# Finding the relation of most edges in the bodies of the first gather pass

## The chip, the cores and the metric

The kernel runs on one core of a Trainium2 chip. The metric is device time in microseconds (us) of one execution, compared by the median of several runs. All times below are of the kernel before the change.

## The reference

Four graph layers run over 3125 nodes with 128 features and 100000 edges that are sorted by destination. Before layers 0, 1, 2 and 3 the nodes are normalised over their features and rectified, and each layer's result is added to `x`. Cut to what matters here:

```python
h = relu(layernorm(x))
x = x + L0(h)     # 8 relations from edge_type_8, weighted sums per destination and relation, 4 bases
x = x + L1(relu(layernorm(x)))   # weighted mean over the incoming edges, one matrix
x = x + L2(relu(layernorm(x)))   # twice: mean per destination and relation, 10 relations, one matrix each
x = x + L3(relu(layernorm(x)))   # mean over incoming edges, root matrix, row norm
# the relation of an edge in L2:
edge_type = argmax(edge_attr_42[:, 16:-16], axis=1)      # 10 numbers for each edge, first maximum wins
```

The counts of edges by destination and by these 10 relations are the divisors of L2's means. The kernel already takes them in its first pass over the edges, beside L0.

## The kernel before

**Tiles and passes.** An edge tile is 128 edges, one on each partition. There are NT = 784 tiles, two to a group, so NG = 392 groups; 16 groups make a body, and a ring has 8 groups. Five passes follow each other: pass 0 (L0; it also counts edges by relation and writes an adjacency matrix to DRAM), pass 1 (L1, dense, from that matrix), passes 2 and 3 (L2's two halves, gathers again) and pass 4, which is folded into pass 3.

**A gather pass.** GpSimd (POOL) issues one indirect DMA for each tile, which fetches 128 rows of the node table into one of 16 ring slots (`pool_fast`, L543). VectorE (DVE) builds one-hot matrices three groups ahead (`dve_build`, L1330 to L1363), TensorE (PE) multiplies them with the gathered rows (`pe_group`, L957 to L986), DVE adds the result into a window of a ring of sums (`dve_add`, L1376), and ScalarE (ACT) places the adjacency piece (L689) and copies the indices of the pair of groups 8 further on into `stage` (`act_stage_pair`, L696). POOL waits for that copy before every fourth gather. So the loop is gather, PE, ACT's copy, next gather, with a ring of 16 gathers between. In one turn of a body DVE runs one build and one add. In certain turns it also closes a block of nodes: turn 5 copies sums (`take`, L620 and L623), turn 7 folds (L1400, L1403), turns 11 and 13 combine and normalise. At turns 0, 4, 8 and 12 DVE loads four ring places into registers (`loads`, L660). The order on each engine is the order in which the code is written; a Python loop unrolls a body, and 23 bodies of pass 0 are one hardware loop (L1574).

**The preparation.** SyncE (SP) issues the loads of all inputs in the order of lines L515 to L528; the edge logits (3920 KB) are issued fourth from last, and the wait `loaded` covers the others. DVE then works alone: it normalises `x` in five batches of five blocks (`dve_stats`: L1271 statistics, L1275, then the wait for ACT's square root of the variance L631, then L1278 and L1279), computes local destinations and a flag that says whether the fast path applies (L1816 to L1860), finds the 10 relations of all edges (`dve_relations`, L1316 to L1320), and computes the fast path's own keys (`dve_fast`, L1608 to L1640). ACT, PE and SP wait for the end of that (`fast_ready`); POOL starts its first 16 gathers as soon as the flag is known, and can't go on until ACT has copied the next indices.

**The relations.** `dve_relations` is five instructions over all 784 tiles: the maximum of each edge's 10 logits (L1316), the comparison of logits and maximum as bf16 (L1317), the product with 10, 9, ..., 1 (L1318), the maximum of that (L1319), and 10 minus it (L1320), in `type10`. In pass 0 `type10` is read by the build of `t_oh` (L1333), eight tiles at a time, and in pass 2 for its key. The logits lie in SBUF over the columns which pass 0's one-hot matrices and pass 1's adjacency pieces use later.

Of the kernel before, what the change touches and what calls it, by code (L numbers as in the profile page):

```python
# [15 lines left out]
BF16 = mybir.dt.bfloat16  # L16
# [3 lines left out]
ALU = mybir.AluOpType  # L20
# [3 lines left out]
P = 128  # L24
# [34 lines left out]
EXTRA = 8  # L59
FLUSHES = 5  # L60
# [10 lines left out]
def graph_layers(nc, x_in, src_in, dst_in, base_in, type8_in, logit_in, w_in, comp_in, bases_in,  # L71
# [24 lines left out]
    assert NB % PIECE == 0 and PAD_DST - N >= NB * WIN  # L96

# [7 lines left out]
    with ctx:  # L105
# [95 lines left out]
        aT = carve(CHUNK)  # L201
        pieces = carve(PIECES * PIECE * CHUNK).rearrange("p (s b n) -> p s b n", s=PIECES, n=CHUNK)
# [28 lines left out]
        logits = carve(NT * R2).rearrange("p (t r) -> p t r", r=R2)  # L231
# [8 lines left out]

        basis = work[:, 0:NBASES * F].rearrange("p (b f) -> p b f", f=F)
        eq = carve(NT * R2 // 2).bitcast(BF16).rearrange("p (t r) -> p t r", r=R2)
# [76 lines left out]
        logits_loaded = sem("logits_loaded")  # L319
        mixed = sem("mixed")  # L320
# [105 lines left out]
        def sp_pass0(sp):  # L426
            for r in range(HEAD // RING):
                sp_flush_ring(sp, r, r % 2)

            def body(j):  # L430
                sp_flush_ring(sp, 2 * j + 2, 0)
                sp_flush_ring(sp, 2 * j + 3, 1)

            early = PIECES if EARLY_CHUNK else 0
            with sp.Fori(0, NB - 2 - early) as j:
                body(j)
            for j in range(NB - 2 - early, NB - 2):

                if EARLY_CHUNK:
                    sp_load_chunk(sp, 0, True, [j - (NB - 2 - early)])  # L440
                body(j)
            sp_flush_ring(sp, ITER - 1, 0)
# [823 lines left out]
        def dve_stats(dve, n, batch):  # L1266
# [9 lines left out]
            last.then_inc(stats_ready, 1)  # L1276
            dve.wait_ge(std_ready, n * NBATCH + batch + 1)
# [35 lines left out]
        def dve_relations(dve):  # L1313
            dve.wait_ge(logits_loaded, 16)

            link(dve.tensor_reduce(top, logits, X, ALU.max))  # L1316
            link(dve.tensor_tensor(eq, logits, top.unsqueeze(2).broadcast_to([P, NT, R2]), ALU.is_equal))  # L1317
            link(dve.tensor_tensor(eq, eq, down[:, :].unsqueeze(1).broadcast_to([P, NT, R2]), ALU.mult))  # L1318
            link(dve.tensor_reduce(type10[:, 0:NT], eq, X, ALU.max))  # L1319
            link(dve.tensor_scalar(type10[:, 0:NT], type10[:, 0:NT], -1.0, float(R2), ALU.mult, ALU.add))  # L1320
# [207 lines left out]
        def dve_gather_pass(dve, k):  # L1528
# [18 lines left out]
            def turns(g, n, b=None):  # L1547
                places = [None] * n
                for u in range(n):
                    if u % AT_ONCE == 0:  # L1550
                        places[u:u + AT_ONCE] = loads(ring_row, g + u, AT_ONCE, mybir.EngineType.DVE,
                                                      SLOTS * P - 1)
# [21 lines left out]
            with dve.Fori(int(k == 3), NB - 2) as j:  # L1574
                turns(BODY * j + HEAD, BODY, j)
# [206 lines left out]
        def dve_general(dve):  # L1782
            norms = roots = 0
            for k in range(PASSES):

                for batch in range(NBATCH):
                    if k:
                        for b in range(batch * BATCH, (batch + 1) * BATCH):
                            dve_combine(dve, k - 1, b, norms)
                        dve.wait_ge(tr_used, (k - 1) * NB + (batch + 1) * BATCH)  # L1790
                    if k and k != 3:
                        dve_stats(dve, norms, batch)
                norms += k != 3
# [11 lines left out]
        def _(dve):  # L1805
# [7 lines left out]
            for batch in range(NBATCH):  # L1813
                dve_stats(dve, 0, batch)
            dve.wait_ge(loaded, 16 * LOADS)
# [47 lines left out]
            dve_relations(dve)  # L1863
# [5 lines left out]
            with dve.Else():  # L1869
                step[0] = steps  # L1870
                dve.wait_ge(pool_prep, POOL_PREP)
# [64 lines left out]
```

## Time and profile before

| what | value |
|---|---|
| median of 3 runs | 3352.47 us (3348.93 to 3355.3) |
| the profiled execution: its own time, its span | 3356.0 us, 3354.2 us |
| POOL busy | 2302.1 us, 69% of the span |
| PE busy, weight loads | 2472.6 us (74%), 1786.4 us (53%) |
| DVE busy, ACT busy | 2066.2 us (62%), 1552.4 us (46%) |
| L543, indirect gathers | 2352 instructions, mean 974 ns |
| L1316 to L1320 | 40.80 to 70.71 us from the span's start |

Busy shares are means over stages that have different limits, so the stages have to be read apart. In the slices of 84 us the first shows DVE at 0.7 and PE at 0.0, the next eleven PE at 0.8 to 0.9 and POOL at 0.7: that is the preparation, then pass 0. A timeline row gives the start, the length of the group of instructions in it, the engine, the line, the operation, the tile written and those read, the shapes and the count; in square brackets stands the idle time before it and what ended it. "issue" there means that the profile shows nothing that the engine waited for.

### The profile page before, as it was taken

How to read it: one execution, taken by the hardware profiler on the slowest of the kernel's cores; microseconds unless marked ns; L12 is line 12 of the kernel's file. 1: busy time of each engine (PE TensorE's matmuls, PEld its weight loads, DVE VectorE, ACT ScalarE, POOL GpSimd, SP SyncE). 2: the span in 40 equal slices, each digit the busy share in tenths (PEclk: the TensorE clock that was granted, in tenths of full speed). 3: DMA queues.
4: the chain of work that ended last, by engine and by line, in shares of the span. 5: the costliest groups of instructions: out<-in, count | busy, mean ns of one | idle time of the engine just before them, and what ended most of it. 6: DMA issues, size and time to landing. Idle time of an engine off the chain costs nothing.

```text
span 3354.2 us, 70172 instructions
## 1 busy us (share of the span) xinstructions
PE 2472.6 (74%) x11593; PEld 1786.4 (53%) x11641; DVE 2066.2 (62%) x7308; ACT 1552.4 (46%) x4317; POOL 2302.1 (69%) x2379
## 2 busy tenths in 40 slices
PE   0899999999999997766666666665766666666666
PEld 0666666666666444555555555553544445444443
DVE  7777777777777335666666656564455555555556
ACT  1666666566566215666666666661222222222221
POOL 4677777777777006777777777774777777777771
PEclk9999999999999995666677777775676766766676
DMA  3456655665677862212112121211211122221111
GB/s 124 87 109 110 109 112 110 109 111 108 124 140 141 238 209 56 54 52 53 53 52 53 53 53 52 53 53 47 53 52 52 52 52 52 52 52 52 52 53 29
DMA packets 278996, 271.09 MB, mean 81 GB/s; under 512 B 203798, under 2 KB 220704, under 8 KB 278816
## 3 DMA queue, kind: packets, MB, share of 16 engines
q0 software_dynamic: 75264, 154.29, 21.2%
q1 hardware_dynamic: 203680, 116.24, 14.2%
q8 instruction: 16, 0.26, 0.0%
q14 instruction: 36, 0.29, 0.0%
HBM read 203.75 MB, written 66.61 MB: 81 GB/s over the span
## 4 chain that ended last, share of the span: by engine, by line
PE 33%; POOL 19%; issue 18%; DMA 11%; DVE 9%; ACT 4%; ACTq 3%; DVEq 2%; SPq 0%; POOLq 0%; PEldq 0%
POOL work L543 19%; PE bank L981 11%; DMA work<-node_table,stage 10%; PE bank L957 10%; PE bank L1022 4%; PE bank L1162 4%; DVE agg L1429 3%; ACT agg L671 2%; PE bank L1018 1%; ACTq L660 1%; PE bank L986 1%; PE bank L964 1%; PE bank L1086 1%; ACT stage L696 1%; DMA adjacency_weights<-agg 1%
## 5 line engine op out<-in xcount | busy, mean ns | idle before, releaser
L543 POOL DMA_INDIRECT work<-node_table,stage x2352 | 2291.2, 974 | 979.9 <-issue 829.2
L957 PE MATMUL bank<-work 128*128 128x140 f32 (+1 forms) x4704 | 1152.5, 366 | 677.2 <-DMA work<-node_table,stage 333.6
L957 PEld LDWEIGHTS bank<-work 128*128 128x128 f32 x4704 | 838.2, 237 | 935.6 <-DMA work<-node_table,stage 328.6
L981 PE MATMUL bank<-agg 128*128 128x350 f32 (+1 forms) x2352 | 815.2, 459 | 0.0
L671 ACT ACTIVATE agg<-iota,agg 128x128 f32<-128x128 f32 x1580 | 540.3, 390 | 222.9 <-issue 182.5
L1376 DVE TENSOR_TENSOR agg<-agg,bank 128x140 f32 (+1 forms) x1176 | 338.9, 288 | 492.4 <-PE bank L957 442.8
L1344 DVE TENSOR_SCALAR work<-iota,key 128x140 f32<-128x140 f32 x1580 | 410.2, 301 | 307.8 <-issue 225.9
L689 ACT ACTIVATE agg<-bank 128x350 f32 x784 | 371.1, 473 | 478.3 <-PE bank L986 235.9
L981 PEld LDWEIGHTS bank<-agg 128*128 128x128 f32 (+1 forms) x2352 | 366.2, 169 | 118.0 <-issue 5.1
L681 ACT ACTIVATE agg<-agg,cols 128x256 f32<-128x256 f32 (+1 forms) x790 | 401.6, 508 | 29.5
L1360 DVE TENSOR_SCALAR agg<-iota,agg,weight 128x350 f32<-128x350 f32 x790 | 341.4, 473 | 81.5 <-PE bank L986 80.1
L696 ACT ACTIVATE stage<-src 128x4 int32 (+1 forms) x588 | 115.4, 196 | 576.0 <-PE bank L957 576.0
L1342 DVE TENSOR_SCALAR work<-iota,key,weight 128x112 f32<-128x112 f32 x790 | 239.5, 355 | 132.6 <-issue 118.8
L1429 DVE SCALAR_TENSOR_TENSOR agg<-bank,inv,agg 128x128 f32<-128x128 f32 (+1 forms) x500 | 175.3, 351 | 67.0 <-DVE agg L1429 0.2
L1363 DVE TENSOR_SCALAR agg<-iota_h,agg 128x350 bf16<-128x350 f16 x790 | 214.9, 313 | 0.0
L1022 PE MATMUL bank<-wts,agg 128*128 128x128 f32 (+1 forms) x1000 | 203.5, 392 | 5.8 <-ACT hT L711 4.2
L1022 PEld LDWEIGHTS bank<-wts,agg 128*128 128x128 f32 (+1 forms) x1000 | 199.2, 302 | 9.6 <-issue 6.1
L986 PEld LDWEIGHTS bank<-agg,ident 128*128 128x128 f32 x782 | 146.6, 190 | 92.5 <-issue 16.2
L1086 PE MATMUL bank<-agg 128*128 128x512 bf16 (+1 forms) x457 | 146.0, 433 | 16.7 <-DVE hb L1474 10.3
L1162 PE MATMUL bank<-agg,hb 128*128 128x512 f32 (+3 forms) x350 | 145.3, 565 | 6.1 <-ACT agg L857 6.1
L986 PE MATMUL bank<-agg,ident 128*128 x782 | 119.8, 241 | 1.4 <-ACT agg L689 1.4
L717 ACT ACTIVATE cols<-f_mv,cols 128x1 f32<-128x1 f32 (+1 forms) x75 | 21.8, 290 | 212.7 <-DVE f_mv L1443 212.7
(167 smaller groups left out, 1501.2 us busy)
## 6 DMA issues: line engine op xcount, KB each, us to landing
adjacency_weights<-agg SPq DMA_DIRECT2D x245, 240.0 KB
agg<-adjacency_weights SPq DMA_DIRECT2D x30, 1280.0 KB, 6.6
work<-node_table,stage POOLq DMA_INDIRECT x2352
agg<-in_logits SPq DMA_DIRECT2D x1, 3920.0 KB, 15.1
node_table<-work SPq DMA_DIRECT2D x48, 64.0 KB
out<-x SPq DMA_DIRECT2D x6, 256.0 KB
node_table<-hb SPq DMA_DIRECT2D x4, 320.0 KB
agg<-adjacency_weights SPq DMA_DIRECT2D x5, 132.5 KB, 2.7
```

Of the source, the lines that this page charges most:

```text
L543: return pool.indirect_dma_start(dst, None, table, bass.IndirectOffsetOnAxis(ap=index, axis=0))
L671: act.activation(dist[:, j, :], iota[:, 0:P], ACT.Abs, bias=neglo[:, bass.ds(GT * g + j, 1)]).then_inc(dist_ready, 1)
L681: act.activation(lo, dist[:, :, :], ACT.Relu, bias=ones, scale=-1.0).then_inc(lo_ready, 1)
L689: act.activation(to, bank[2 + u % BANKS][:, 0:NB * WIN].rearrange("p (b n) -> p b n", n=WIN), ACT.Copy).then_inc(placed, 1)
L957: last = pe.matmul(ps[:, 0:n], msg[:, s, :], oh[:, s % (OHRING * GT), 0:n], start=(j == 0), stop=(j == GT - 1))
L981: last = pe.matmul(pa, lo, a, start=(j == 0), stop=(j == GT - 1 and carry is None))
L986: last = pe.matmul(first, ident[:, :], abuf[:, :, before, bass.ds(carry, 1)], start=False, stop=True)
L1022: last = pe.matmul(bank[5 + r // 4][0:m, (r % 4) * F:(r % 4 + 1) * F], S[:, r, 0:m], wts[:, r, :], start=True, stop=True)
L1162: last = pe.matmul(bank[0][:, 0:w], hb[0:m, a, :], pieces[0:m, p, i, 0:w], start=(a == 0), stop=(a == NB - 1))
L1344: last = dve.tensor_scalar(o, iota[:, 0:n], key[:, c], None, ALU.is_equal)
L1360: last = dve.tensor_scalar(a_oh_w[:, s, :], iota[:, 0:NB * WIN], akey[:, c], weight[:, c], ALU.is_equal, ALU.mult)
L1376: dve.tensor_tensor(win, win, ps[:, 0:slices * WIN].rearrange("p (r n) -> p r n", n=WIN), ALU.add).then_inc(acc_done, 1)
```

## The change

The relations are no longer found for all 784 tiles in the preparation. `dve_relations` now takes a first tile, a number of tiles and one of the five steps. The preparation runs the five steps over the first 104 tiles; then each of the first 17 bodies of pass 0 runs them for 40 more tiles, one step each ahead of turns 0, 2, 4, 8 and 10 on DVE (104 + 17 x 40 = 784). A step waits for the one before it by a new semaphore, `type_step`. For this the 23 bodies become two hardware loops, of 17 and of 6. The logits move to the last columns of the adjacency pieces, and SP waits for the last step of the last of the 17 bodies before it loads the first adjacency piece of pass 1, in the 19th body. Besides, the first norm's `dve_stats` is split: the statistics of batch b + 1 now run on DVE ahead of `dve_scales` (the former L1278 and L1279) of batch b.

```diff
+FIRST_TILES, BODY_TILES = 104, 40
...
+    REL_BODIES = (NT - FIRST_TILES) // BODY_TILES
...
         col[0] = col_prep
-        logits = carve(NT * R2).rearrange("p (t r) -> p t r", r=R2)
...
+        col[0] = max(col[0], col_pieces)
+        best = carve(FIRST_TILES)
+        eq = carve(FIRST_TILES * R2 // 2, BF16).rearrange("p (t r) -> p t r", r=R2)
+        col[0] = col_pieces + PIECES * PIECE * CHUNK - NT * R2
+        logits = carve(NT * R2).rearrange("p (t r) -> p t r", r=R2)
...
                 if EARLY_CHUNK:
+                    sp.wait_ge(type_step, 5 * (REL_BODIES + 1))
                     sp_load_chunk(sp, 0, True, [j - (NB - 2 - early)])
...
             last.then_inc(stats_ready, 1)
+
+        def dve_scales(dve, n, batch):
+            b0 = batch * BATCH
             dve.wait_ge(std_ready, n * NBATCH + batch + 1)
             link(dve.reciprocal(rstd[:, b0:b0 + BATCH], rstd[:, b0:b0 + BATCH]))
...
-        def dve_relations(dve):
+        def dve_relations(dve, t0, n, j, i):
+            def done(ins):
+                ins.then_inc(type_step, 1)
+            at = bass.ds(t0, n)
+            if i:
+                dve.wait_ge(type_step, 5 * j + i)
+            if i == 0:
+                done(dve.tensor_reduce(best[:, 0:n], logits[:, at, :], X, ALU.max))
+            elif i == 1:
+                done(dve.tensor_tensor(eq[:, 0:n, :], logits[:, at, :],
+                                       best[:, 0:n].unsqueeze(2).broadcast_to([P, n, R2]), ALU.is_equal))
+            elif i == 2:
+                done(dve.tensor_tensor(eq[:, 0:n, :], eq[:, 0:n, :],
+                                       down[:, :].unsqueeze(1).broadcast_to([P, n, R2]), ALU.mult))
+            elif i == 3:
+                done(dve.tensor_reduce(type10[:, at], eq[:, 0:n, :], X, ALU.max))
+            else:
+                done(dve.tensor_scalar(type10[:, at], type10[:, at], -1.0, float(R2), ALU.mult, ALU.add))
+                dve.wait_ge(type_step, 5 * j + 5)
+
+        def dve_all_relations(dve):
             dve.wait_ge(logits_loaded, 16)
-            link(dve.tensor_reduce(top, logits, X, ALU.max))
...
+            for i in range(5):
+                dve_relations(dve, 0, FIRST_TILES, 0, i)
...
-            def turns(g, n, b=None):
+            def turns(g, n, b=None, relations=False):
                 places = [None] * n
                 for u in range(n):
+                    if relations and u in (0, 2, 4, 8, 10):
+                        dve_relations(dve, BODY_TILES * b + FIRST_TILES, BODY_TILES, b + 1,
+                                      (0, 2, 4, 8, 10).index(u))
...
-            with dve.Fori(int(k == 3), NB - 2) as j:
+            first = int(k == 3)
+            if k == 0:
+                with dve.Fori(0, REL_BODIES) as j:
+                    turns(BODY * j + HEAD, BODY, j, True)
+                first = REL_BODIES
+            with dve.Fori(first, NB - 2) as j:
                 turns(BODY * j + HEAD, BODY, j)
...
             for batch in range(NBATCH):
                 dve_stats(dve, 0, batch)
+                if batch:
+                    dve_scales(dve, 0, batch - 1)
+                dve.wait_ge(stats_ready, batch + 1)
+            dve_scales(dve, 0, NBATCH - 1)
             dve.wait_ge(loaded, 16 * LOADS)
```

What the change moves is on VectorE alone; the other engines' programs keep their order. The names in the rows below are those of SBUF tensors; `agg` holds everything that is carved out of it (logits, one-hot matrices, the ring), `work` the gathered rows and their one-hot matrices. First VectorE at the end of the preparation, before:

```order
L1862 TENSOR_SCALAR down<-iota 128x10
L1316 TENSOR_REDUCE agg<-agg 128x784
L1317 TENSOR_TENSOR agg<-agg 128x7840
L1318 TENSOR_TENSOR agg<-agg,down 128x7840
L1319 TENSOR_REDUCE type<-agg 128x784
L1320 TENSOR_SCALAR type<-type 128x784
L1865 TENSOR_LOAD flag
```

The same place on VectorE in the changed kernel:

```order
L1915 TENSOR_SCALAR down<-iota 128x10
L1338 TENSOR_REDUCE agg<-agg 128x104
L1340 TENSOR_TENSOR agg<-agg 128x1040
L1343 TENSOR_TENSOR agg<-agg,down 128x1040
L1346 TENSOR_REDUCE type<-agg 128x104
L1348 TENSOR_SCALAR type<-type 128x104
L1918 TENSOR_LOAD flag
```

The five instructions stay where they were, over 104 tiles in place of 784. Now VectorE at the head of a body of pass 0 in the loop, before:

```order
L1574 UNCONDITIONAL_BRANCH
L1574 ISA
L660 TENSOR_LOAD ring_row
L660 ISA x8
L1337 REGISTER_ALU
L1342 ISA
L1342 TENSOR_SCALAR work<-iota,key,weight 128x112
```

The head of the first of the two loops on VectorE in the changed kernel:

```order
L1619 UNCONDITIONAL_BRANCH
L1619 ISA
L1338 REGISTER_ALU
L1338 TENSOR_REDUCE agg<-agg 128x40
L672 ISA
L672 TENSOR_LOAD ring_row
L672 ISA x8
L1377 REGISTER_ALU
L1382 ISA
L1382 TENSOR_SCALAR work<-iota,key,weight 128x112
```

The first step now stands between the branch and the register loads. VectorE from the add of turn 1 to the build of turn 2 in the changed loop, where only the two rows of L1336 and L1340 are new:

```order
L1416 ISA
L1416 TENSOR_TENSOR agg<-agg,bank 128x9x14
L1336 ISA
L1340 TENSOR_TENSOR agg<-agg 128x400
L1382 ISA
L1382 TENSOR_SCALAR work<-iota,key,weight 128x112
```

The comparison stands between an add and the next build, with two inputs in SBUF; the product and the second maximum stand likewise ahead of turns 4 and 8, the last step ahead of turn 10.

## Rows read from the trace of the kernel before

**Rows 1.** The page: the chain that ended last, shares of the span by engine.

```profile
PE 33%; POOL 19%; issue 18%; DMA 11%; DVE 9%; ACT 4%; ACTq 3%; DVEq 2%; SPq 0%; POOLq 0%; PEldq 0%
```

**Rows 2.** Timeline of DVE, from the flag to the first turn of pass 0.

```profile
40.80 8.32 DVE L1316 TENSOR_REDUCE agg<-agg 128x784 f32<-128x7840 f32 x1
49.15 8.32 DVE L1317 TENSOR_TENSOR agg<-agg 128x7840 bf16<-128x7840 f32 x1
57.51 4.24 DVE L1318 TENSOR_TENSOR agg<-agg,down 128x7840 bf16<-128x7840 bf16 x1
61.79 8.32 DVE L1319 TENSOR_REDUCE type<-agg 128x784 f32<-128x7840 bf16 x1
70.14 0.57 DVE L1320 TENSOR_SCALAR type<-type 128x784 f32<-128x784 f32 x1
...
73.41 0.57 DVE L1616 TENSOR_SCALAR agg<-src 128x784 int32<-128x784 int32 x1
...
82.01 0.28 DVE L1330 TENSOR_TENSOR n_oh<-iota,local 128x112 bf16<-128x112 f32 x1 [0.75 <-PEq L1183]
```

**Rows 3.** Timeline of POOL, the first gathers.

```profile
42.95 1.11 POOL L543 DMA_INDIRECT work<-node_table,stage  x1 [31.19 <-ACT stage L881]
...
49.37 8.92 POOL L543 DMA_INDIRECT work<-node_table,stage  x1 [0.30 <-issue]
58.59 3.97 POOL L543 DMA_INDIRECT work<-node_table,stage  x1 [0.30 <-issue]
62.87 0.94 POOL L543 DMA_INDIRECT work<-node_table,stage  x1 [0.30 <-issue]
...
73.23 0.96 POOL L543 DMA_INDIRECT work<-node_table,stage  x1 [0.30 <-issue]
93.11 0.94 POOL L543 DMA_INDIRECT work<-node_table,stage  x1 [18.92 <-ACT stage L696]
...
107.31 0.95 POOL L543 DMA_INDIRECT work<-node_table,stage  x1 [0.30 <-issue]
...
124.33 0.95 POOL L543 DMA_INDIRECT work<-node_table,stage  x1 [6.05 <-ACT stage L696]
```

**Rows 4.** Timeline of all engines: ACT's first copy of indices in pass 0.

```profile
92.10 0.19 ACT L696 ACTIVATE stage<-src 128x4 int32<-128x4 int32 x1
```

**Rows 5.** Stretch of one body of pass 0: busy us of each engine (instructions), clock, DMA share, GB/s.

```profile
124.00:165.00 41.00, 38.69 (x218) 28.74 (x216) 30.37 (x103) 26.66 (x76) 31.23 (x32) 1.00 0.60 115
```

**Rows 6.** Waits of POOL, 124 to 1094 us: total us, times, longest.

```profile
POOL work L543 <- issue: 210.0, 689, 0.3
POOL work L543 <- ACT stage L696: 26.2, 59, 6.0
```

**Rows 7.** Waits of DVE, 124 to 1094 us.

```profile
DVE work L1342 <- issue: 114.1, 84, 2.0
DVE agg L1360 <- PE bank L986: 76.6, 130, 2.1
DVE agg L1376 <- PE bank L964: 42.9, 34, 1.9
DVE work L1342 <- PE bank L964: 9.9, 11, 1.0
```

**Rows 8.** Timeline of ACT and of POOL in a body: a copy of indices, the gather that reads them.

```profile
298.77 0.18 ACT L696 ACTIVATE stage<-src 128x4 int32 x1
...
305.31 1.04 POOL L543 DMA_INDIRECT work<-node_table,stage  x1 [0.30 <-issue]
```

**Rows 9.** Timeline of DVE: end of the first norm, and one maximum over 784 columns.

```profile
20.33 0.19 DVE L1278 RECIPROCAL rstd<-rstd 128x5 f32<-128x5 f32 x1 [0.83 <-ACT rstd L631]
...
25.39 0.57 DVE L1816 CAST agg<-agg 128x784 f32<-128x784 int32 x1 [1.99 <-DMA cols<-in_alpha]
...
34.42 0.97 DVE L1840 TENSOR_REDUCE checks<-agg 128x1 f32<-128x784 f32 x1
```

**Rows 10.** Timeline of all engines, 70 to 165 us: short two-input operations on DVE.

```profile
105.50 6.67 DVE L1308 SCALAR_TENSOR_TENSOR wts<-work,comp,wts 128x128 f32<-128x128 f32 x24
```

More of the change, by code:

```diff
@@ L96, in graph_layers @@
     assert NB % PIECE == 0 and PAD_DST - N >= NB * WIN
+    REL_BODIES = (NT - FIRST_TILES) // BODY_TILES
+    assert FIRST_TILES + REL_BODIES * BODY_TILES == NT and REL_BODIES <= NB - 2 - PIECES
+    assert FIRST_TILES >= GT * (HEAD + BODY + LAG + HALF) and BODY_TILES >= GT * BODY and BODY_TILES <= FIRST_TILES
     def rows(b):
@@ L201, in graph_layers @@
         aT = carve(CHUNK)
+        col_pieces = col[0]
         pieces = carve(PIECES * PIECE * CHUNK).rearrange("p (s b n) -> p s b n", s=PIECES, n=CHUNK)
@@ L239, in graph_layers @@
         top = carve(NT)
+        col[0] = max(col[0], col_pieces)
[3 more added lines that the diff above has]
+        logits = carve(NT * R2).rearrange("p (t r) -> p t r", r=R2)
         basis = work[:, 0:NBASES * F].rearrange("p (b f) -> p b f", f=F)
-        eq = carve(NT * R2 // 2).bitcast(BF16).rearrange("p (t r) -> p t r", r=R2)
         counts = agg[0:R2, R0 * N:(R0 + 1) * N]
@@ L319, in graph_layers @@
         logits_loaded = sem("logits_loaded")
+        type_step = sem("type_step")
         mixed = sem("mixed")
@@ L1311, in dve_mix, with dve_left_relations @@
             dve.sem_inc(mixed, 1)
-        def dve_relations(dve):
-            dve.wait_ge(logits_loaded, 16)
-            link(dve.tensor_reduce(top, logits, X, ALU.max))
[L1317 to L1320, printed above, removed]
+        def dve_relations(dve, t0, n, j, i):
[18 more added lines that the diff above has]
+        def dve_all_relations(dve):
+            dve.wait_ge(logits_loaded, 16)
+            for i in range(5):
+                dve_relations(dve, 0, FIRST_TILES, 0, i)
+        def dve_left_relations(dve):
+            with dve.Fori(0, REL_BODIES) as j:
+                for i in range(5):
+                    dve_relations(dve, BODY_TILES * j + FIRST_TILES, BODY_TILES, j + 1, i)
         def dve_build(dve, k, g, slot):
@@ L1573, in dve_gather_pass @@
                 turns(HEAD, BODY, 0)
-            with dve.Fori(int(k == 3), NB - 2) as j:
+            first = int(k == 3)
+            if k == 0:
+                with dve.Fori(0, REL_BODIES) as j:
+                    turns(BODY * j + HEAD, BODY, j, True)
+                first = REL_BODIES
+            with dve.Fori(first, NB - 2) as j:
                 turns(BODY * j + HEAD, BODY, j)
@@ L1792, in dve_general @@
                         dve_stats(dve, norms, batch)
+                        dve_scales(dve, norms, batch)
                 norms += k != 3
@@ L1862, in _ @@
             link(dve.tensor_scalar(down[:, :], iota[:, 0:R2], -1.0, float(R2), ALU.mult, ALU.add))
-            dve_relations(dve)
+            dve_all_relations(dve)
             dve.wait_ge(flag_ok, 1)
@@ L1870, in _ @@
                 step[0] = steps
+                dve_left_relations(dve)
                 dve.wait_ge(pool_prep, POOL_PREP)
```

## The prediction

> **What bounds the kernel now.** I read the chain that ended last first, then the stretches, then timelines of the two places that the change touches. The chain has no single owner: PE 33%, POOL 19%, DMA 11%, DVE 9% [rows 1]. So each stage has to be asked by itself.
>
> In the preparation DVE alone works. The five relation steps run from 40.80 to 70.71 us, 29.9 us without a gap over 0.04, and the fast path's keys follow until the first turn of pass 0 at 82.01 [rows 2]. POOL is ahead of all this: it starts its 16 ring slots at 42.95, issues the last at 73.23, and then sits idle for 18.92 us until ACT copies the next indices at 92.10 [rows 3, 4]. That copy stands behind PE's first groups, these behind DVE's first build. So DVE's preparation sets the start of the pass, and POOL has time to spare.
>
> In pass 0 itself the roles change. A stretch of 41.00 us holds 32 gathers, which is one body [rows 5]. POOL's gaps are the usual 0.30 us in 689 cases. The gaps that ACT's copy ended are 26.2 us in 59 cases; less the 6.05 at 124.33 [rows 3] these are 20.2 us in 58, 0.35 each, hardly over the usual [rows 6]. These are 748 gathers in 970 us, 1.297 us each and 41.5 us for the 32 of a body, where 0.95 + 0.30 would give 40.0. POOL is thus the bound of the pass, and ACT's copy comes in good time: the indices copied at 298.77 are used at 305.31, 6.4 us after the copy ends [rows 8]. DVE is not the bound: it is busy for 30.4 of the 41 us [rows 5], and its waits that PE ended come to 76.6 + 42.9 + 9.9 = 129.4 us between 124 and 1094 us [rows 7], in 970 / 41.5 = 23.4 bodies, 5.5 us in each. Another 114.1 us, 4.9 a body, are gaps ahead of L1342 that no event ended, at loop heads and register loads.
>
> **The preparation gets shorter.** L1316 needs 8.32 us for 7840 columns [rows 2], a maximum over 784 columns 0.97 [rows 9]. That is 1.042 ns a column and 0.15 us fixed. From the same fixed part L1318 has (4.24 - 0.15) / 7840 = 0.522 ns, L1320 (0.57 - 0.15) / 784 = 0.536. Over 104 tiles the steps are 1.24, 1.24, 0.69, 1.24 and 0.21 us, with four gaps of 0.03 together 4.74. They end at 45.54, and what followed 70.71 follows this: 25.2 us earlier. I take 25.2 for the path. PE, ACT and SP wait for the same end of the preparation and move with it.
>
> POOL must be ready then too. Its 16 gathers would take 16 x 1.25 = 20 us from 42.95, if two of them were not 8.92 and 3.97 us long: those ran while L1317 and L1318 did and ended 0.82 and 0.81 us after them [rows 2, 3]. With these steps at 1.24 and 0.69 us the stretching shrinks to about 0.5 us. The keys of L1608 to L1640 now meet about seven gathers. I charge up to 3 us, and POOL is free near 66.5; ACT's copy comes at 92.10 - 25.2 = 66.9. POOL still waits a little. What is late at the next place is covered by its gap of 6.05 us [rows 3]. The other direction, gathers that slow the keys: L1616 took 0.57 us beside the gather at 73.23, which is what L1320 took [rows 2, 3]. A cost of zero is one end; a whole gather's 0.94 us for each of the seven, 6.6, the other. I take 0.5, since L1616 is such a case itself.
>
> **Each of 17 bodies gets longer on DVE.** For 40 tiles the steps are 0.57, 0.57, 0.36, 0.57 and 0.17 us, 2.24 in all, one ahead of each of turns 0, 2, 4, 8 and 10. Register work and the waits on `type_step` come on top; each of them waits for a step at least two turns old, but for the last, which waits for itself. I charge that to nothing, since the 5.5 us of waits for PE cover 2.24 and as much again. What is queued behind an added step is the build and the add of its turn, and PE waits for these. A step of 0.57 us is short against the 6.4 us by which ACT's copy is early, so what PE loses does not reach POOL. If the cover were gone, the price would be 17 x 2.24 = 38 us.
>
> **What the steps do to POOL** is the open term. While L1317 ran, with two inputs in SBUF, no gather ended: the one begun at 49.37 came 0.82 us after its end [rows 2, 3]. Against that, the 24 operations of L1308 with two SBUF inputs, each about 0.3 us long, from 105.50 to 112.17, left the gathers alone: that at 107.31 took 0.95 [rows 3, 10]. The two long steps in a body are between these in length. One end is nothing. The other: both catch a gather right at their start, which then lasts 0.57 + 0.82 - 0.94 = 0.45 us and 0.36 + 0.82 - 0.94 = 0.24 us longer, 0.69 a body, 11.7 in 17. A gather starts every 1.25 us, so one falls into a step of 0.57 with chance 0.46 and loses half of it less 0.13, and into the 0.36 with 0.29. That is 0.08 to 0.13 a body. I take 0.13, in all 2.2 us, nearer the short operations. The maxima cost POOL nothing, as L1319 did (the gather at 62.87 within it took 0.94) [rows 3].
>
> The Trainium skill has a rule here (SBUF — State Buffer, Who interferes with whom): a vector operation with two SBUF inputs holds up GpSimd's reads, but by inference not its writing of DMA descriptors. By that the added comparisons and products cost POOL nothing. The gather of 8.92 us speaks against the inference, the row of L1308 for it.
>
> **What costs nothing.** The first norm: its batches wait 0.83 us for ACT's roots, four of which vanish (3.3 us). But DVE then waits for the input loads until 25.39, now 1.99 us [rows 9]; that wait grows by what the norm saves. The cover is the loads; without it 3.3 us would be gained. SP's new wait for 90 steps: the last is done in turn 10 of the 17th body, and SP asks in the 19th. The second loop is one more loop head on DVE, under the 2.0 us of the longest unexplained gap [rows 7], once. Passes 1 to 3 run the same code, later or sooner as a whole.
>
> **The sum.** -25.2 + 0.5 + 2.2 = -22.5 us. The profiled execution took 3356.0 us (span 3354.2), 3.5 above the median; it would become 3333.5. The median of 3352.47 becomes 3330.0.
>
> **The rivals.**
> - *The comparisons block POOL in every body* as L1317 did: 11.7 in place of 2.2 us, 3339.5. For it speaks the gather of 8.92 us, against it that the turns' phase against the gathers would have to be the worst in every body. 0.15.
> - *They never block it*: 2.2 us less, 3327.8. For it L1308, against it L1317. This is the rule of the Trainium skill named above. 0.2.
> - *The first ring becomes the bound*: if the first 16 gathers still ended at 74.2, only POOL's idle 18.9 us could be won, and the time would be 3352.5 - 18.9 + 2.2 = 3335.8. Against it: 11 us of those gathers are the two stretched ones. 0.08.
> - *DVE becomes the bound of pass 0*, the case on the other side: the added steps hold up the adds, PE with them, ACT's copy loses its 6.4 us of lead within some bodies, and each body grows by 2.24 us. 17 x 2.24 = 38.1 against 25.2 gives +12.9, 3365.4. It decides from 25.2 / 17 = 1.48 us a body. The waits of 5.5 us a body speak against it; for it, that three of the steps stand where DVE has its register loads. 0.04.
> - *The norm's part does work*, since the loads come earlier than they seem: 3.3 us more, 3326.7. Against it: the landing does not depend on DVE. 0.03.
>
> **How the numbers follow.** The forecast itself has 0.5. The range takes in the first three rivals, the fifth, and a shift of some 0.2 us a body either way in the holdups that POOL already has (41.5 a body against 40.0): 3323 to 3342. Outside are the slower case and the tails, near 0.15. A measurement of this kernel can tell about 0.2% from no change, 6.7 us. Faster by more: all but the slower case and a stack of bad ends, 0.93. Within: 0.03. Slower: 0.04.
>
> **What would show it.** In the changed profile the first turn of pass 0 should stand near 57 us, the second ring's first gather near 68 with a gap well under 18.92, the body at 41.5 to 41.8 us with POOL's gaps still 0.30, and DVE's wait for the loads at about 5 us. Wrong would be: gaps of POOL ended by ACT's copy in most bodies (DVE then bounds), gathers of 1.3 to 1.4 us beside each comparison (the ports), or a first turn later than 59.

## The result and the profile after

| | before | changed |
|---|---|---|
| median, range of 4 runs | 3351.84 us (3348.93 to 3355.3) | 3329.01 us (3328.4 to 3329.22) |
| profiled execution, its span | 3356.0 us, 3354.2 us | 3329.2 us, 3327.4 us |

The ratio is 0.9931, 95% interval 0.9914 to 0.9948: 22.8 us less, where the prediction had 22.5. The profiled executions differ by 26.8 us, since that of before lies 4.2 us above its median and that of the changed kernel 0.2. A second set of runs of the same changed kernel gave 0.9913 (0.9897 to 0.9928), about 28 us. So the gain lies between some 23 and 28 us. The differences below are to be read against the spread: the runs of one kernel in one set span 0.8 to 12 us, and the median of the kernel before moved from 3351.84 to 3359.23 us over the four sets of runs. So a difference of 2 or 3 us between two medians shows nothing, and medians of different sets are best compared by their ratios to the kernel before, which ran in each set.

First DVE from the end of the first norm to the first turn, which answers to [rows 2, 9]:

```profile
24.21 0.19 DVE L1293 RECIPROCAL rstd<-rstd 128x5 f32<-128x5 f32 x1 [2.36 <-ACT rstd L643]
24.43 0.17 DVE L1294 SCALAR_TENSOR_TENSOR shift<-mv,rstd 128x5 f32<-128x5 f32 x1
25.41 0.57 DVE L1869 CAST agg<-agg 128x784 f32<-128x784 int32 x1 [0.81 <-DMA cols<-in_alpha]
...
40.81 1.24 DVE L1338 TENSOR_REDUCE agg<-agg 128x104 f32<-128x1040 f32 x1
42.08 1.24 DVE L1340 TENSOR_TENSOR agg<-agg 128x1040 bf16<-128x1040 f32 x1
43.36 0.70 DVE L1343 TENSOR_TENSOR agg<-agg,down 128x1040 bf16<-128x1040 bf16 x1
44.10 1.24 DVE L1346 TENSOR_REDUCE type<-agg 128x104 f32<-128x1040 bf16 x1
45.37 0.23 DVE L1348 TENSOR_SCALAR type<-type 128x104 f32<-128x104 f32 x1
46.64 0.35 DVE L1656 CAST place_row<-agg 1x392 int32<-1x392 f32 x1 [1.04 <-issue]
...
55.15 0.97 DVE L1682 SCALAR_TENSOR_TENSOR key<-agg,local 128x784 f32<-128x784 f32 x1
...
57.05 0.28 DVE L1370 TENSOR_TENSOR n_oh<-iota,local 128x112 bf16<-128x112 f32 x1 [0.74 <-PEq L1195]
```

The five steps end at 45.60, the prediction had 45.54. The first turn comes at 57.05 in place of 82.01, 24.96 us earlier. The norm behaves otherwise than predicted: its last root is waited for until 24.21, before until 23.01, and so the wait for the loads has become shorter, 0.81 us.

POOL's first gathers, which answer to [rows 3]:

```profile
42.97 1.34 POOL L555 DMA_INDIRECT work<-node_table,stage  x1 [31.21 <-ACT stage L893]
...
48.51 1.30 POOL L555 DMA_INDIRECT work<-node_table,stage  x1 [0.30 <-issue]
...
55.35 1.59 POOL L555 DMA_INDIRECT work<-node_table,stage  x1 [0.30 <-issue]
...
63.94 1.09 POOL L555 DMA_INDIRECT work<-node_table,stage  x1 [0.30 <-issue]
68.16 0.94 POOL L555 DMA_INDIRECT work<-node_table,stage  x1 [3.13 <-ACT stage L708]
...
99.45 0.95 POOL L555 DMA_INDIRECT work<-node_table,stage  x1 [5.28 <-ACT stage L708]
...
1066.29 1.11 POOL L555 DMA_INDIRECT work<-node_table,stage  x1 [0.30 <-issue]
1244.67 0.94 POOL L555 DMA_INDIRECT work<-node_table,stage  x1 [177.27 <-issue]
```

The gathers of 8.92 and 3.97 us are gone; the longest of the first ring is that at 55.35, which ends 0.82 us after L1682, a step of the keys with two inputs in SBUF. The second ring starts at 68.16 in place of 93.11, 24.95 us earlier, with a gap of 3.13 in place of 18.92. The last gather of pass 0 starts at 1066.29, in the trace of before at 1093.13: 26.84 earlier. So from the second ring on pass 0 takes 998.1 us, before 1000.0. The 17 bodies with added steps cost nothing that can be seen. Pass 2 starts its first gather at 1244.67, before at 1270.98: from the last gather of pass 0, with pass 1 between, it takes 178.4 us, before 177.9, so the new wait on SP holds up nothing that stands out.

The waits of POOL and DVE in pass 0, 100 to 1067 us, which answer to [rows 6, 7] (total us, times, longest), and the stretch of one body, which answers to [rows 5]:

```profile
POOL work L555 <- issue: 209.4, 687, 0.3
POOL work L555 <- ACT stage L708: 25.0, 61, 5.3
```

```profile
DVE work L1382 <- issue: 97.9, 83, 1.9
DVE agg L1400 <- PE bank L998: 53.4, 115, 1.4
DVE agg L1416 <- PE bank L976: 40.9, 34, 2.4
DVE work L1382 <- PE bank L976: 7.6, 11, 1.0
```

```profile
300.00:341.00 41.00, 38.17 (x213) 28.25 (x213) 31.68 (x105) 26.80 (x77) 31.25 (x33) 1.00 0.61 111
```

POOL still makes its 32 or 33 gathers in 41 us with gaps of 0.3. DVE's waits for PE fell from 129.4 to 53.4 + 40.9 + 7.6 = 101.9 us, and the gaps ahead of the build that no event ended from 114.1 to 97.9. Together that is 44 us less, where the steps need 17 x 2.24 = 38. They were done in time in which DVE had been idle.

### The profile page after: what moved, and what is told of

Read it like the earlier page. It is cut to its first block, busy times and chain, and to the rows that moved or that the text cites. A ratio compares the mean times of both kernels' runs of the same rounds, so it can differ in the third digit from the quotient of the medians.

```text
span 3327.4 us, 70395 instructions
## 1 busy us (share of the span) xinstructions
PE 2458.7 (74%) x11593; PEld 1776.3 (53%) x11641; DVE 2074.9 (62%) x7393; ACT 1552.4 (47%) x4317; POOL 2293.0 (69%) x2379
## 4 chain that ended last, share of the span: by engine, by line
PE 32%; POOL 21%; issue 20%; DMA 11%; DVE 7%; ACT 4%; ACTq 3%; DVEq 1%; POOLq 0%; SPq 0%; PEldq 0%
POOL work L555 21%; PE bank L993 11%; DMA work<-node_table,stage 11%; PE bank L969 9%; PE bank L1034 4%; PE bank L1174 4%; DVE agg L1469 3%; ACT agg L683 2%; ACTq L672 1%; PE bank L1030 1%; PE bank L998 1%; PE bank L976 1%; ACT stage L708 1%; ACT agg L701 1%; PE bank L1098 1%
## 5 line engine op out<-in xcount | busy, mean ns | idle before, releaser
L1400 DVE TENSOR_SCALAR agg<-iota,agg,weight 128x350 f32<-128x350 f32 x790 | 344.5, 477 | 58.8 <-PE bank L998 57.2
L1382 DVE TENSOR_SCALAR work<-iota,key,weight 128x112 f32<-128x112 f32 x790 | 238.2, 352 | 118.6 <-issue 103.8
L1098 PE MATMUL bank<-agg 128*128 128x512 bf16 (+1 forms) x457 | 144.2, 429 | 16.5 <-DVE hb L1514 9.8
```

Of the source, the lines that this page charges most:

```text
L1400: last = dve.tensor_scalar(a_oh_w[:, s, :], iota[:, 0:NB * WIN], akey[:, c], weight[:, c], ALU.is_equal, ALU.mult)
```

## The experiments

Three theories of the added steps were on trial. "Room": they lie in DVE's idle time and cost nothing. "Holds": the steps with two SBUF inputs lengthen gathers, 2 us or more. "Load": they delay DVE's adds, and part of it reaches POOL. Three more questions stood beside these: what the norm is worth, what the gap of 5.28 us at the second body is worth, and what holds POOL's gathers in the bodies anyway. All edits are made to the changed kernel, and kernels named in one table ran together. Where the mean of a gather is given, it is that of POOL's gathers from 130 to 1050 us; what pass 0 takes is counted from the start of the second ring to the start of the last gather, as above. Over the same stretch a gather is counted as held by an operation if it lasts over 0.945 us and ends 0.81 to 0.83 us after that operation's end; its excess is what it lasts over 0.945.

### First set: parts taken away

The changed kernel once more, for the spread:

> The changed kernel once more, as the reference for the other three kernels of this set: 3329 us, 22 to 25 us under the kernel before by every theory.

`e1_no_steps` leaves out the steps in the bodies, and SP's wait for them; the relations of the other 680 tiles stay at zero:

```diff
-                    turns(BODY * j + HEAD, BODY, j, True)
+                    turns(BODY * j + HEAD, BODY, j)
...
-                    sp.wait_ge(type_step, 5 * (REL_BODIES + 1))
...
+            mark(dve.memset(type10[:, FIRST_TILES:NT], 0.0))
```

> The changed kernel without the steps in the bodies: the relations are found for the first 104 tiles alone, those of the other 680 tiles are left at zero, so counts and layer 2 are not computed. Theory 'holds' (the prediction): the steps cost POOL 0.13 us a body, so this is 2.2 us faster than the changed kernel, 3327. Theory 'room': DVE has room and no gather falls into a step, so within 1 us of the changed kernel. Theory 'load': the steps delay PE through the adds, 5 us or more faster, and POOL's gaps that ACT's copy ends shrink.

`e2_old_norm` puts the first norm back as it was, each batch's scales right behind its statistics:

```diff
-                if batch:
-                    dve_scales(dve, 0, batch - 1)
-                dve.wait_ge(stats_ready, batch + 1)
-            dve_scales(dve, 0, NBATCH - 1)
+                dve_scales(dve, 0, batch)
```

> The changed kernel with the first norm as before, each batch waiting for its own roots. Theory 'loads cover it' (the prediction): within 0.5 us of the changed kernel, and DVE's first conversion of the destinations starts at 25.4 us in both. Rival 'the norm counts': up to 3.3 us slower.

`e8_mix_spread` takes `dve_mix`, the 32 operations that stand on DVE between first and second ring (24 of them are the run of L1308 in [rows 10]), apart and puts four of them behind the add of each turn of the second ring:

```diff
...
-                turns(RING * r, RING)
-                if k == 0 and r == 0:
-                    dve_mix(dve)
+                turns(RING * r, RING, mix=k == 0 and r == 1)
```

> The changed kernel with the 32 operations that mix the bases into weights (8.4 us in one piece after the first ring, while POOL waits 5.3 us) spread over the eight turns of the second ring, four after each add. If that gap is on the path, as the prediction has it for whatever delays POOL at the start: 3 to 5 us faster than the changed kernel, and the gap of 5.28 us shrinks to under 2. If DVE can't take four operations a turn beside builds and adds, the gap only moves: same time.

| kernel | median us (range) | ratio to before (95%) |
|---|---|---|
| changed, again | 3327.29 (3326.29 to 3328.75) | 0.9913 (0.9897 to 0.9928) |
| e1_no_steps | 3330.71 (3324.44 to 3331.33) | 0.9917 (0.9904 to 0.9931) |
| e2_old_norm | 3326.43 (3324.21 to 3328.86) | 0.9907 (0.9892 to 0.9922) |
| e8_mix_spread | 3326.52 (3323.8 to 3334.48) | 0.9907 (0.9891 to 0.9922) |

Without the steps the kernel is no faster, so the larger sum of "load" is not there. The medians alone could not tell 2.2 us, but the gathers can. This is their row in `e1_no_steps`; that of the changed kernel, which stands in the second set, has the same mean:

```profile
L554 POOL DMA_INDIRECT work<-node_table,stage x709 | 700.6, 988 | 220.1 <-issue 201.6 <-ACT stage L707 18.5
```

The excess of all gathers is 34.0 us in both kernels, and in the changed kernel no gather is held by a step (3 in the trace of its second set of runs, with 0.4 us in all). So the 2.2 us of "holds" are not there either, and the gain comes from the shorter preparation. The norm's part is worth nothing that can be seen. Spreading the mix removes the gap of 5.28 us, yet the median is only 0.8 us lower. The profiled execution of `e8_mix_spread`, the slowest of its four (3334.48), takes 999.2 us for pass 0 in place of 998.1: its first 32 gathers from the second ring on take 4.9 us less, but two later gaps of POOL are 2.72 and 2.27 us (in the changed kernel one of 1.77), and the excess of the gathers is 36.6 us. In that execution what is won is given back; since late gaps of over 1 us come to between 1.3 and 5.9 us in these traces, whether it is always so is not shown.

### Second set: the steps multiplied, and a long step by itself

`e4_steps_x2` and `e5_steps_x4` do each step of the bodies two and four times, the copies into columns of their own (`range(1)` in the one, `range(3)` in the other; the maxima and the last step likewise):

```diff
+            for c in range(3 if not isinstance(j, int) else 0):
+                e2, b2 = more_eq[c][i % 2], more_best[c][i // 2]
...
+                elif i == 1:
+                    dve.tensor_tensor(e2, logits[:, at, :],
+                                      best[:, 0:n].unsqueeze(2).broadcast_to([P, n, R2]), ALU.is_equal)
...
```

> Every step in the 17 bodies is done twice (the extra one into scratch that nobody reads): 2.24 us more of DVE in a body. DVE's waits for PE in the changed kernel are 53.4 + 40.9 + 7.6 us in some 23.3 bodies, 4.4 us a body. Theory 'room': the same time as the changed kernel within 2 us, those waits near 2.2 us a body. Theory 'load': a body grows by 2.24 us, 38 us slower than the changed kernel.

> Every step four times: 6.7 us more of DVE in a body than the changed kernel, over the 4.4 us of waits for PE. Theory 'room': the room is now used up, a body grows by 6.7 - 4.4 = 2.3 us or more, 39 us or more slower than the changed kernel, and POOL's gaps end with ACT's copy. If the unexplained gaps at register loads hide part of the steps too, less: 0 to 39.

`e6_long_two` adds a comparison of 1040 columns with two inputs to turns 6 and 14 of the 17 bodies, `e7_long_one` a maximum over the same 1040 columns with one input:

```diff
+                    if relations and u in (6, 14):
+                        dve.tensor_tensor(eq2[:, :, :], logits[:, 0:FIRST_TILES, :],
+                                          logits[:, FIRST_TILES:2 * FIRST_TILES, :], ALU.is_equal)
```

```diff
+                    if relations and u in (6, 14):
+                        dve.tensor_reduce(best2[:, :], logits[:, 0:FIRST_TILES, :], X, ALU.max)
```

> Two more comparisons of 1040 columns with two inputs in SBUF (1.24 us each, result unused) ahead of turns 6 and 14 of the 17 bodies: 2.5 us more of DVE in a body, within the 4.4 us of waits. A gather starts every 1.25 us, so each of them meets one. Theory 'holds': a gather that starts inside ends 0.82 us after the comparison, 0.5 us later than otherwise on average, 17 x 2 x 0.5 = 17 us slower than the changed kernel, and gathers of 1.3 to 2.0 us stand in the trace. Theory 'never' (the rule on two SBUF inputs and descriptor writing): no gather is longer, same time within 2 us.

> The same with two maxima over 1040 columns (one input, 1.24 us each) at the same places: the same load on DVE without a second input. Both theories: gathers stay at 0.94 us beside them; the same time as the changed kernel within 2 us. So the difference to the kernel with two comparisons is what the second input costs.

| kernel | median us (range) | ratio to before (95%) |
|---|---|---|
| e4_steps_x2 | 3328.91 (3325.13 to 3332.12) | 0.9911 (0.9894 to 0.9928) |
| e5_steps_x4 | 3349.01 (3343.31 to 3354.53) | 0.9974 (0.9963 to 0.9985) |
| e6_long_two | 3335.66 (3334.41 to 3343.71) | 0.9927 (0.991 to 0.9943) |
| e7_long_one | 3330.45 (3329.68 to 3332.2) | 0.9914 (0.9898 to 0.9931) |

Twice the steps cost nothing, so the room is at least 4.5 us a body. They do hold gathers: 20, with an excess of 4.4 us. But the excess of all gathers is 30.9 us, less than the 34.0 of the changed kernel, since those behind the one-hot operation of 350 columns come to 17.1 us, where the changed kernel has 22.0 and `e7_long_one` 18.4. So holds don't simply add up. Four times the steps cost 20 us by the medians, 14 to 19 by the gains over the kernel before (9.0 in place of 22.8 to 28.2), and the first reading would be that DVE has become the bound. The waits of e5 from 100 to 1060 us speak against that:

```profile
POOL work L559 <- issue: 210.0, 689, 0.3
POOL work L559 <- ACT stage L712: 12.9, 39, 1.3
...
DVE work L1400 <- issue: 44.8, 49, 1.8
DVE agg L1418 <- PE bank L1002: 39.0, 70, 2.1
DVE agg L1434 <- PE bank L980: 38.2, 33, 2.3
```

POOL hardly waits for ACT, and DVE still waits 77 us for PE. What has grown is the gather itself. This is the gathers' row of the changed kernel and then of e5, from 130 to 1050 us (busy us, mean ns, idle before):

```profile
L555 POOL DMA_INDIRECT work<-node_table,stage x711 | 702.8, 988 | 218.1 <-issue 199.6 <-ACT stage L708 18.5
```

```profile
L559 POOL DMA_INDIRECT work<-node_table,stage x698 | 707.4, 1013 | 213.8 <-issue 201.2 <-ACT stage L712 12.6
```

25 ns for each of the 768 gathers from the second ring on are 19 us, and pass 0 takes 1016.2 us in place of 998.1. 35 gathers, up to 2.21 us long, are held by a comparison or a product of the steps, with an excess of 16.5 us. So the expectation of 39 us or more was wrong on this kernel: its price was DVE time that runs out, and it was gathers that are held.

The pair e6 and e7 shows what holds them. The profiled execution of e6 is the slowest of its four (3343.71). In e6 a gather that begins in the middle of the added comparison is held, one that begins with it is not. POOL and DVE of e6, two of the added comparisons (L1597):

```profile
304.20 0.95 POOL L558 DMA_INDIRECT work<-node_table,stage  x1 [0.30 <-issue]
...
326.48 1.41 POOL L558 DMA_INDIRECT work<-node_table,stage  x1 [0.30 <-issue]
```

```profile
304.16 1.30 DVE L1597 TENSOR_TENSOR agg<-agg 128x1040 bf16<-128x1040 f32 x1
...
325.84 1.23 DVE L1597 TENSOR_TENSOR agg<-agg 128x1040 bf16<-128x1040 f32 x1
```

The gather at 304.20 begins 0.04 us after the comparison and takes its usual 0.95; it is the comparison that takes 1.30 in place of 1.23. The gather at 326.48 begins 0.64 us into the other one and ends at 327.89, 0.82 us after that one's end, like the two long gathers of [rows 3]. Each of the 34 added operations met one gather that began about with it or inside it. 21 of these began between 0.07 us before and 0.03 us after its start and lasted 0.94 or 0.95; the 13 that began later lasted 1.04 to 1.98 us, and each ended 0.82 us after the comparison. In e7 all 34 gathers lasted 0.94 to 0.96. (Left out are gathers that began in an operation's last 0.05 us: in both kernels they lasted 1.01 to 1.04 us and ended 0.98 or 0.99 us after it, so the second input is not the cause there.) An example of e7, POOL and DVE:

```profile
344.87 0.96 POOL L558 DMA_INDIRECT work<-node_table,stage  x1 [0.30 <-issue]
```

```profile
344.55 1.23 DVE L1597 TENSOR_REDUCE agg<-agg 128x104 f32<-128x1040 f32 x1
```

So in this pair it is the comparison with its second input that holds a gather, and only a gather that comes later than the operation. The two operations also differ in what they write (1040 columns against 104). That the writing holds the gather is not ruled out by this pair, but e10 speaks against it: there an operation that writes 350 columns to SBUF and reads its numbers from PSUM holds none. By the medians the second input costs 5.2 us here (3335.66 less 3330.45); the 13 held gathers have an excess of 7.7 us in the trace. Of the expected 17 us the price of a hold was about right (0.6 us each, 0.5 expected), but 21 of the 34 gathers began where nothing is held. The Trainium skill (SBUF — State Buffer, Who interferes with whom) says that the order of issue decides who blocks, which these rows show. It also says that an operation with two SBUF inputs contends with a GpSimd instruction that reads SBUF, but, by inference, not with the writing of descriptors. A gather reads its indices from `stage` in SBUF and issues a DMA as well. So the gather of 1.41 us agrees with the first half of that, and which of the two was held these runs don't tell; the prediction, which took from the second half that the steps cost POOL nothing, left the reading of the indices out.

The steps of the changed kernel have the same second input and yet cost nothing. The starts of its gathers show why; POOL and DVE in one body:

```profile
313.54 0.94 POOL L555 DMA_INDIRECT work<-node_table,stage  x1 [0.30 <-issue]
```

```profile
313.60 0.57 DVE L1340 TENSOR_TENSOR agg<-agg 128x400 bf16<-128x400 f32 x1
```

The gather begins 0.06 us ahead of the comparison. In 5 of the 17 bodies a gather began within 0.06 us before to 0.03 us after the start of L1340, and all five lasted 0.94. In the other 12 it began 0.34 to 0.77 us ahead. In none did a gather begin further inside the comparison, where even phases would have let about 7 of 17 begin. At the product, L1343, 8 gathers began 0.31 us after its start. That is 0.05 us before its end, and the end plus 0.82 comes before the gather's usual end, so nothing was held. The prediction took the phases as even. They are not: the starts come in clusters, and in e6 too 11 of the 34 began 0.06 us ahead of the operation and 10 began 0.03 us after its start. What sets them is not shown. Four comparisons in a row, as in e5, last 2.3 us, longer than the 1.25 us from gather to gather, so they can hardly miss one.

### Third set: the cause of the 20 us, and POOL's ordinary holdups

`e9_x4_one_input` is e5 with the extra comparisons and products replaced by maxima that take as long, so that DVE has the load of e5 without the second inputs:

```diff
-                    dve.tensor_tensor(e2, logits[:, at, :],
-                                      best[:, 0:n].unsqueeze(2).broadcast_to([P, n, R2]), ALU.is_equal)
+                    dve.tensor_reduce(b3[c][0], logits[:, 0:n, :], X, ALU.max)
...
```

> As the kernel with every step four times, but the three extra comparisons and the three extra products of a body are maxima over as many columns (400) and over half as many (200): the same load on DVE, one input in place of two. That kernel took 3349 us, 20 over the changed one, and in its trace gathers of 1.3 to 2.5 us stood beside comparisons, while POOL's gaps stayed at 0.3. Theory 'holds' (two inputs in SBUF keep a gather that starts inside waiting): the 20 us vanish, within 3 us of the changed kernel (3327 to 3332). Theory 'load' (DVE's length delays PE): still 15 us or more slower.

`e10_iota_psum` lets pass 0's two weighted one-hot matrices (L1382 and L1400 of the changed kernel, L1342 and L1360 of before) read the numbers 0 to 511 from a bank of PSUM, into which DVE copies them once at the start:

```diff
-                    last = dve.tensor_scalar(o, iota[:, 0:n], key[:, c], weight[:, c], ALU.is_equal, ALU.mult)
+                    numbers = bank[6] if k == 0 else iota
+                    last = dve.tensor_scalar(o, numbers[:, 0:n], key[:, c], weight[:, c], ALU.is_equal, ALU.mult)
...
-                    last = dve.tensor_scalar(a_oh_w[:, s, :], iota[:, 0:NB * WIN], akey[:, c], weight[:, c],
+                    last = dve.tensor_scalar(a_oh_w[:, s, :], bank[6][:, 0:NB * WIN], akey[:, c], weight[:, c],
...
+            mark(dve.tensor_copy(bank[6][:, :], iota[:, :]))
```

> The changed kernel with the numbers 0 to 511, from which pass 0's two kinds of weighted one-hot matrices are compared, read from a PSUM bank that pass 0 leaves free instead of SBUF. Of the 24 us by which 545 gathers of the changed kernel are longer than 0.945, some 16 end 0.82 us after the one-hot operation of 350 columns and some 3 after that of 112. If SBUF input and output together make these hold POOL, the holds go: a body falls from 41.5 towards 40.4 us, 20 to 28 us faster (3300 to 3308). Each 350-column operation then needs longer, some 0.5 in place of 0.37 us from start to start, 4 to 5 us of DVE in a body, within what the kernel with four-fold steps stood. If DVE's load binds instead: the same or slower than 3328.

`e11_iota_and_mix` is e10 with the edit of e8:

> The same with the mixing of the bases spread over the second ring. Alone that won POOL's gap of 5.3 us and gave it back within pass 0. If it was given back to holds of the one-hot operations, it stays won here: 3 to 5 us under the kernel with the numbers in PSUM alone. Otherwise the same time within 2 us.

| kernel | median us (range) | ratio to before (95%) |
|---|---|---|
| e9_x4_one_input | 3334.03 (3332.97 to 3335.2) | 0.9927 (0.991 to 0.9943) |
| e10_iota_psum | 3309.24 (3307.28 to 3311.21) | 0.985 (0.9834 to 0.9866) |
| e11_iota_and_mix | 3307.34 (3306.32 to 3308.03) | 0.9846 (0.983 to 0.9863) |

In e9 15 of the 20 us vanish, though DVE is busier than in e5 (377.2 against 371.1 of the 420 us from 300 to 720 us), and the mean gather is back at that of the changed kernel. The gathers of e9 from 130 to 1050 us:

```profile
L560 POOL DMA_INDIRECT work<-node_table,stage x708 | 699.8, 988 | 221.1 <-issue 202.3 <-ACT stage L713 18.8
```

So the held gathers are the cause of most of e5's price. Whether anything remains is open. The median lies some 5 us above the changed kernel's, more than "holds" expected, but against the kernel before of its own set e9 gains 25.2 us, within the 22.8 to 28.2 of the changed kernel. In the trace pass 0 takes 1002.4 us in place of 998.1 at the same mean gather, and the difference lies in gaps of POOL that ACT's copy ended. Two of them:

```profile
301.50 0.94 POOL L560 DMA_INDIRECT work<-node_table,stage  x1 [1.91 <-ACT stage L713]
...
885.31 0.95 POOL L560 DMA_INDIRECT work<-node_table,stage  x1 [3.08 <-ACT stage L713]
```

Gaps like the second stand between 850 and 1010 us in the trace of each kernel: 1.77 us in the changed one, 3.92 in e1, which has no steps. But from 130 to 850 us no other trace has a gap of over 0.9 us that ACT's copy ended, and e9 has two, the other of 1.00 us. So a small share of "load" is possible.

In e10 the pass itself is faster, though DVE works more. The same row of POOL in e10, and two rows of DVE from 300 to 720 us, first of the changed kernel, then of e10:

```profile
L555 POOL DMA_INDIRECT work<-node_table,stage x723 | 688.6, 952 | 227.2 <-issue 204.9 <-ACT stage L708 22.3
```

```profile
L1400 DVE TENSOR_SCALAR agg<-iota,agg,weight 128x350 f32<-128x350 f32 x326 | 141.7, 476 | 20.4 <-PE bank L998 19.6
L1382 DVE TENSOR_SCALAR work<-iota,key,weight 128x112 f32<-128x112 f32 x328 | 98.8, 352 | 47.6 <-issue 41.9 <-PE bank L976 2.2 <-DVE type L1348 1.8
```

```profile
L1401 DVE TENSOR_SCALAR agg<-bank,agg,weight 128x350 f32<-128x350 f32 x336 | 198.3, 631 | 0.0
L1383 DVE TENSOR_SCALAR work<-bank,key,weight 128x112 f32<-128x112 f32 x336 | 116.0, 386 | 16.9 <-issue 9.7 <-PE bank L976 3.6 <-DVE type L1348 1.8
```

The gather falls from 988 to 952 ns, near the 940 of one that nothing holds, and pass 0 takes 977.0 us in place of 998.1. In the changed kernel 185 of the 768 gathers from the second ring on are held by the operation of 350 columns, with 22.0 of the 34.0 us of excess; in e10 none is, and the excess of all gathers is 6.8 us. The median is just above the 3300 to 3308 expected. The two DVE operations get longer: between 112 and 350 columns the price is (476 - 352) / 238 = 0.52 ns a column with the numbers in SBUF and (631 - 386) / 238 = 1.03 ns from PSUM. The form with 0.52 ns holds POOL, that with 1.03 doesn't; whether it is the place of the operand or the pace that frees POOL, these runs don't tell apart. DVE is now busy for 397.0 of these 420 us, before the edit for 326.9, which is 6.9 us more a body where 4 to 5 were expected, so little room is left there. e11 is 1.9 us below e10 (3 to 5 expected), which these runs don't tell apart. It has the lowest median: 0.9846 of the kernel before, about 52 us less (3359.23 in that set).

## Why the prediction was right, and where not

- **The preparation gets shorter, -25.2.** Right: 24.96 at the first turn and 24.95 at the second ring. Of the quarter of a microsecond that is missing, 0.15 is in the keys, which take 11.45 us from the last step to the first turn, before 11.30. POOL was free at 65.0 (predicted 66.5), and its wait for ACT's copy remained, at 3.13 us. The rival of the first ring as the bound is out.
- **+0.5 for gathers beside keys.** The keys lost about 0.15. The gathers beside them were lengthened instead, up to 1.59 us, and POOL's gap covered that.
- **+2.2 for steps that hold POOL.** Wrong in size, near zero. The price of a hold was right (end of the operation plus 0.82), the random phase was not: no gather began inside a step where a hold would have lengthened it. Even by random phases the sum was high: a wait that falls evenly from 0.45 and 0.24 us to nothing gives (0.45² + 0.24²) / (2 x 1.25) = 0.10 us a body, not 0.13. The rival "never block" had the right number but not its reason, for e5 and e6 show that such operations do hold gathers. The row of L1308 could not speak for it: an operation of 0.28 us, its end plus 0.82, lets a gather last 1.10 us at most. The worst-phase rival at 11.7 us is out here; e5 shows that such a price exists at four times the steps.
- **The 17 bodies on DVE, nothing.** Right, and the room is larger than the 5.5 us of waits for PE. From 300 to 720 us, 420 / 41 = 10.2 bodies, DVE is busy for 326.9 us in the changed kernel, 377.2 in e9 and 397.0 in e10: 4.9 and 6.9 us a body more, and neither makes DVE the bound. The gaps that no event ended, which the prediction set beside the cover, were cover too: 114.1 us before, 97.9 after, 44.8 in e5, 34.0 in e10. The sum of 38 us for "cover gone" was never paid.
- **The first norm, nothing.** Right in the sum, by e2 too, but by another way than predicted. The prediction let four waits of 0.83 us vanish and the wait for the loads grow to 5 us. In fact the last root came 1.20 us later and that wait shrank to 0.81. ACT's own rows show why: it takes a root, waits 0.45 us for DVE's scales, applies them to five blocks, and only then takes the next root. The pace is 2.7 us a batch in both kernels, and it is ACT's. What was moved made the first batch later: its scales now stand behind the second batch's statistics, DVE's reciprocal for it comes at 13.46 in place of 12.31 us, and ACT waits 1.55 us for them in place of 0.46. ACT's roots and applications of the changed kernel:

```profile
18.46 0.28 ACT L643 ACTIVATE rstd<-mv,cols 128x5 f32<-128x5 f32 x1
19.20 2.03 ACT L651 ACTIVATE hb<-x,shift,rstd 128x128 f32<-128x128 f32 x5 [0.45 <-DVE shift L1294]
21.14 0.28 ACT L643 ACTIVATE rstd<-mv,cols 128x5 f32<-128x5 f32 x1
21.88 2.03 ACT L651 ACTIVATE hb<-x,shift,rstd 128x128 f32<-128x128 f32 x5 [0.46 <-DVE shift L1294]
23.82 0.28 ACT L643 ACTIVATE rstd<-mv,cols 128x5 f32<-128x5 f32 x1
```

DVE's statistics of the next batch were moved beside ACT's work, but ACT was the one that was waited for. The rival by which this part works is out.
- **The size.** 22.8 us in the first comparison and about 28 in the second, against 22.5. With the two charges of 2.7 us taken out the sum would have been 25.2, between the two. That 22.5 met the first comparison to 0.3 us is in part luck: the traces have 24.95 us at the second ring, and neither charge was paid.

## What to carry to other kernels

Work on an engine that sits in a one-time preparation could be moved into the loop for nothing here, since that engine waits there and the moved steps held hardly a gather; its gaps without a named releaser were room too, for they shrank with load. A price per overlap is not a price per instruction: the phases decide and need not be even, so bound it by the worst phase and look at the trace. And before the added operations are suspected, ask which operations already hold the bound engine: here the place of one operand was worth some 20 us, where the whole change gave 23 to 28.

## What was not expected of the hardware

- In e6 a gather was held by the added DVE operation only where it began after it; one that began up to about 0.03 us later still went first, and then the DVE operation took 0.07 us longer (1.30 in place of 1.23).
- A held gather ended 0.81 or 0.82 us after the operation that held it, for operations of 8.32, 4.24, 1.23 and 0.97 us.
- The one-hot operation of 350 columns with the numbers in SBUF, at 0.52 ns a column, holds gathers; with the numbers in PSUM it takes 1.03 ns a column and doesn't. Maxima with one input didn't: of 20 gathers of e7's and 60 of e9's pass 0 that began inside one, none lasted over 0.96 us (those in its last 0.13 us left out).
